# Two transformer blocks on eight cores: fewer idle matmuls on TensorE, more of them ahead of the first transpose

## The edit

`WARM` goes from 3 to 6. In the string `TENSOR` the characters of the real steps stay in the same order. The thirteen `f` behind the first transpose (the first `0`) become six, the one and the three around the first tile's scores become two and three, and all later `f`, from the one behind the next `cd1` on, are gone. The strings of the other engines are unchanged.

```diff
-WARM = 3
+WARM = 6
...
 TENSOR = (
-    "0fffffffffffff00cd1f0fff0cd1f0c01001ffff1fff0dfff00f0w00w10f1fff1ff0ww0010w0wwwww01100g111010010000001001100100010010001"
-    "h00000001100111110110110111111011010001011011111f01110ffffff0f1fff10100f01ff11f1100ff10fffff1ffffffffffffffff1fff1fff01f"
-    "00g111f1100fffffffffff101000fffff000101h1011110111111110101")
+    "0ffffff00cd1ff0fff0cd10c0100110d000w00w10110ww0010w0wwwww01100g111010010000001001100100010010001h00000001100111110110110"
+    "11111101101000101101111101110011010001111100101110100g1111100101000000101h1011110111111110101")
```

## What the kernel has to compute

```python
x = _layernorm(x + L0_attn(x))            # one head with rotary, 64 positions
x = _layernorm(x + L0_xattn(x, ctx))      # 16 heads of 8
x = _layernorm(x + L0_ffn(x))             # one head, then 8 experts 128 -> 512 -> 128, all weighed by a softmax
x = _layernorm(x + L1_attn(x))            # 16 heads, band of 64 positions each way
x = _layernorm(x + L1_xattn(x, ctx))      # 16 heads, inner norms, gelu
x = _layernorm(x + L1_ffn(x))             # 8 experts 128 -> 256 -> 128 (silu), two of them weighed per token
```

## Where the time went without the edit

| | before |
|---|---|
| time, median of 3 runs | 121.44 us (121.24 to 121.55) |
| the profiled execution's own time | 121.19 us |
| span of the profiled core (core 1) | 119.4 us; all cores 118.8 to 119.4 |
| mean granted TensorE clock of the cores | 0.992 to 0.999 |
| TensorE matmuls busy (page, 1314 of them) | 109.9 us, 92% of the span |
| of these, idle matmuls of line 415 | 97, 16.5 us |
| VectorE, ScalarE, GpSimd busy | 83.0, 60.3, 52.9 us |

### Profiler output for the unedited kernel

The page is one execution under the profiler, slowest core; times in us unless marked ns, Lnnn a source line. Parts: engine busy times, 40 slices in busy tenths (PEclk is TensorE's granted clock), DMA queues, the critical chain, the costliest instruction groups (busy, mean ns, idle before and its releaser), DMA issues.

```text
span 119.3 us, 3495 instructions; the slowest of 8 cores (118.8 to 119.4 us)
## 1 busy us (share of the span) xinstructions
PE 109.9 (92%) x1314; PEld 89.7 (75%) x1314; DVE 83.0 (70%) x286; ACT 60.3 (51%) x164; POOL 52.9 (44%) x89
## 2 busy tenths in 40 slices
PE   4799999999999999999999999899998999999940
PEld 0586756765799988998799986587675987899930
DVE  0229989934937664655692748985769788899991
ACT  4002332541058657977866854666579773423400
POOL 8200499999507879786924790310300103000012
PEclk9999999999999999999999999999999999999999
DMA  3999999999920000000000000000000000000001
GB/s 98 211 224 317 316 345 348 310 335 352 357 102 0 8 3 0 5 0 5 0 0 5 0 0 8 0 0 5 0 3 0 5 0 0 5 0 3 5 0 44
DMA packets 2481, 10.21 MB, mean 86 GB/s; under 512 B 408, under 2 KB 1056, under 8 KB 1568
## 3 DMA queue, kind: packets, MB, share of 16 engines
q1 hardware_dynamic: 2464, 9.98, 26.5%
HBM read 9.84 MB, written 0.13 MB: 84 GB/s over the span
## 4 chain that ended last, share of the span: by engine, by line
PE 64%; DVE 22%; issue 4%; ACT 4%; DMA 3%; POOLq 1%; POOL 0%; DVEq 0%
PE bank L404 8%; PE bank L648 7%; PE bank L407 5%; PE bank L415 5%; PE bank L409 5%; PE bank L408 5%; PE bank L547 5%; DVE probs L970 3%; DVE mx L968 3%; PE bank L697 3%; PE bank L419 3%; DVE ys L1026 3%; PE bank L530 3%; DMA head<-in_head 3%; PE bank L447 2%
## 5 line engine op out<-in xcount | busy, mean ns | idle before, releaser
L1196 POOL TENSOR_TENSOR wmix<-wmix 128x512 f16<-128x512 f32 (+1 forms) x24 | 23.8, 996 | 5.0 <-ACT wmix L862 4.1
L407 PE MATMUL bank<-x,wmix 128*128 128x128 f16 x128 | 23.7, 219 | 0.0
L409 PE MATMUL bank<-x,wmix 128*128 128x128 f16 x128 | 23.7, 219 | 0.0
L408 PE MATMUL bank<-x,wmix 128*128 128x128 f16 x128 | 23.7, 219 | 0.0
L1214 POOL TENSOR_TENSOR rstd<-ve,half 128x1 f32<-128x1 f32 x8 | 4.6, 575 | 35.8 <-DVE ve L884 35.8
L415 PE MATMUL bank<-idle 128*128 128x256 f16 x97 | 16.5, 294 | 0.0
L1210 POOL TENSOR_TENSOR h<-h 128x256 f16<-128x256 f32 x16 | 10.7, 672 | 12.9 <-ACT h L811 12.8
L407 PEld LDWEIGHTS bank<-x,wmix 128*128 128x128 f16 x128 | 12.7, 99 | 0.6 <-DVE x L1014 0.2
L408 PEld LDWEIGHTS bank<-x,wmix 128*128 128x128 f16 x128 | 12.5, 98 | 0.3
L409 PEld LDWEIGHTS bank<-x,wmix 128*128 128x128 f16 x128 | 12.5, 98 | 0.0
L415 PEld LDWEIGHTS bank<-idle 128*128 128x128 f16 x97 | 10.1, 107 | 2.8 <-issue 1.3
(11 more groups left out here) (194 smaller groups left out, 249.4 us busy)
## 6 DMA issues: line engine op xcount, KB each, us to landing
wmix<-in_wmix SPq DMA_DIRECT2D x7, 1024.0 KB, 15.9
watt<-in_watt SPq DMA_DIRECT2D x1, 900.0 KB, 18.9
watt<-in_watt SPq DMA_DIRECT2D x1, 584.0 KB, 7.1
watt<-in_watt SPq DMA_DIRECT2D x2, 256.0 KB, 3.5
head<-in_head SPq DMA_DIRECT2D x1, 192.0 KB, 3.0
cs<-in_ctx SPq DMA_DIRECT2D x1, 128.0 KB, 4.3
out<-head SPq DMA_DIRECT2D x2, 64.0 KB, 1.5
head<-in_head SPq DMA_DIRECT2D x1, 93.5 KB, 4.2
```

The lines of the kernel that those rows point to most:

```text
L407: mm(out, left(0), right(0), start=first, stop=False, skip_group_check=check)
L408: mm(out, left(0), right(1), start=False, stop=False, skip_group_check=check)
L409: return mm(out, left(1), right(0), start=False, stop=last, skip_group_check=check)
L1196: g.tensor_tensor(wmix[:, 1, at], wmix32[:, at], wmix[:, 0, at], ALU.subtract).then_inc(*lo_by_pool.done(n))
```

## Forecast, written ahead of the run

The prediction took TensorE to set the pace at the start, where the change acts. It summed 121.4 - 1.2 - 0.2 = 120.0 us and predicted 120.1 us, 119.0 to 122.3 us, with 0.66 for faster.

## On the chip

Slower: a run takes 1.7% more time than it did.

| | before | after |
|---|---|---|
| time, median | 121.44 us (121.24 to 121.55) | 124.75 us (122.70 to 126.92, 4 runs) |
| ratio | | 1.0166 (95% interval 1.0124 to 1.0207): slower |
| the profiled execution's own time | 121.19 us | 122.70 us |
| spans of the cores | 118.8 to 119.4 us | 118.0 to 120.8 us |
| mean granted clock of the cores | 0.992 to 0.999 | 0.946 to 0.986 |

The profiled execution is the fastest of the four; in the other three the slowest core had a mean granted clock of 0.914, 0.927 and 0.928 and a span of 125.1, 122.2 and 123.6 us. The forecast was 120.1 us, faster.

The account below looks back on a forecast made before the run.

Parts of the forecast that it names:

- 1.2 us gained at the start: Fewer idle matmuls after the first transpose: projections start at about 5.3 us instead of 6.69, 1.2 us of 1.4 reaching the end.
- 0.2 us by idle matmuls removed later: Later idle matmuls mostly end just as the awaited operand arrives; 0.2 us in the sum for dropping them.
- a fall of the clock that it held for less likely: At least one core falls to 1.2 GHz in 82.33 to 85.35 us; time about 122.8 us; 0.24 for slower.
- the rotated weights to be ready: At the start, the rotated weights that the projections need are written by 4.79 us, before the projections begin.
- no transfer on the way to the first mixture: From projections to first mixture only projections, exponentials and norms wait on each other, so most of 1.4 us arrives.
- a sooner clock: At the start, continuous TensorE work from 1.18 us may raise the clock sooner, worth some tenths of a us.
- real matmuls interrupt the quiet: From 82.33 to 85.35 us two real matmuls, 0.49 us, remain; they were the reason to hold a clock fall less likely.
- the only long stretch left that sparse: Only 82.33 to 85.35 us, where 21 idle matmuls stood, was claimed to be so sparse after the change.
- real matmuls fill over half of the time: Everywhere outside 82.33 to 85.35 us, real matmuls were claimed to keep TensorE busy over half of the time.
- some 3 us: After a clock fall at 82.33 to 85.35 us, about 3.5 us of matmuls take up to twice as long, on the path.
- 0.1 to 0.3 us: Gain claimed from dropping all the later idle matmuls, which mostly end just as the awaited operand arrives.

## Looking back

### Why the prediction was wrong

It forecast 120.1 us, from 1.2 us gained at the start, 0.2 us by idle matmuls removed later, and a fall of the clock that it held for less likely. The kernel became slower: 124.75 us, a ratio of 1.0166.

**The main cause.** Without the 80 later idle matmuls the chip takes TensorE's clock from 2.4 to 1.2 GHz where real matmuls are sparse, and the work behind runs at half the speed. In the profiled execution of the changed kernel all eight cores fell between 82 and 89 us, two of them also near 18 us and a third also near 73 us, where none of the kernel before fell before its matmuls were over. With the new start alone and all 80 kept the kernel took 120.06 us, against 121.05 us for the kernel before on that chip. With the new start and only the 62 idle matmuls from 54 us on removed it took 121.78 us, with only the 18 between 9 and 27 us removed 121.46 us. Their ratios to the kernel before are 0.9932, 1.0049 and 1.0034, so the start gave 0.8 us and the two removals cost 1.4 and 1.2 us, each known to 0.5 us at best. That adds up to -0.8 + 1.4 + 1.2 = +1.8 us, and the ratio of the whole change says 2.0 us. The sum takes the two falls as independent. The medians give more, 1.7 and 1.4 us for the removals and 3.3 us for the whole; the whole has four executions only, from 122.70 to 126.92 us, and for the longer three no trace shows where the clock fell.

**The start was right in its mechanism and nearly in its size.** The prediction said that thirteen idle matmuls of 213 ns kept the projections waiting although their operands were there, and forecast them at 5.3 us instead of 6.69, with 1.2 us left at the end. Seven cores began them at 5.1 to 5.8 us, and the start alone gave 1.0 us by the medians, 0.8 us by the ratio. Core 7, the slowest, began at 6.02 us: its transpose waited for its input until 4.18 us, and the rotated weights, which the projections need, were written at 5.88 us. The forecast took the rotated weights to be ready and saw no transfer on the way to the first mixture. But with seven idle matmuls fewer the projections waited up to 0.86 us for the rotation on other cores, and with the new start alone the slowest core waited 1.07 us for a transfer of weights at 9.91 us.

The tenths that the prediction hoped for from a sooner clock came on seven cores and not on the eighth. Equal matmuls show the clock up at 4 to 7 us on seven cores of the changed kernel, where all cores of the kernel before had it at 7.9 to 10 us; on core 7 it came only near 10 us, and took back the 0.7 us gained ahead of its projections, so that 0.1 us was left at the first mask product. What gives a core 1.3 to 2.3 us counts only as far as the slowest gets it.

**The step that failed: "I hold that for less likely, since real matmuls interrupt the quiet."** They did not keep the clock up. On core 3 two matmuls begin at 80.98 us, and the next at 83.48 us after a wait of 2.01 us for VectorE; in 81 to 84 us TensorE was busy for 0.80 us of 3. The granted clock of the next 3 us was 0.66, and sixteen score matmuls took 1.16 us instead of 0.69. The Trainium skill, "TensorE: Matmul & The Clock Gate", section "HAM oscillation — how this bites in real kernels", describes a kernel whose waits for transfers between bursts of matmuls let the clock go cold each time. The trace shows the same between two attention stages, but here the longest wait was the 2.01 us for VectorE, and the matmuls behind it did not stop the fall.

**The second failed step: the stretch from 82.33 us on was "the only long stretch left that sparse".** The chip also took the clock at 17 to 21 us on two cores, around the first exponentials of the two tiles, where a core waits 0.52, 0.39 and 0.28 us between short matmuls. Core 7 was busy for 2.31 us of 3 from 15 to 18 us, and had a granted clock of 0.50 from 21 to 24 us. So the prediction's mark for the rest of the kernel, that real matmuls fill over half of the time, was no safe one, and this stretch had to be in the sum with a chance of its own.

**A size that was off.** Had the clock fallen, some 3 us were to be lost at once. The late fall costs a core less, 0.4 to 1.4 us in the changed kernel (from the first product of the first mixture's down projection to the first of the second's it takes 55.3 to 56.1 us, not 54.7 to 54.9), and in the kernel with only the late ones removed 0.6 to 1.9 us. VectorE and the waits for it set part of that stretch, which may be why it is less than forecast; no run tests this. The early fall costs 1.2 to 2.0 us (11.9 and 12.1 us from the first mask product to the shared bias product, where the undisturbed cores take 10.1 to 10.7). What makes it dear is that one of eight cores is enough: their latest sets the time. With only the 18 early ones removed, seven of eight executions had a core with a mean clock of 0.967 or less, and the eighth was the fastest.

**What the later idle matmuls cost.** The prediction gave their removal 0.1 to 0.3 us. With 37 of the 80 out, and 43 kept in the sparse stretches at 16 to 20, 71 and 83 us, the ratio to the kernel before was 0.9927, with all kept it was 0.9932. So no gain shows from taking them out. That does not make the 37 useless: without them seven of ten executions had a core with a mean clock of 0.957 to 0.986, each time the slowest one, and one execution took 123.22 us; with them no core was under 0.988 in five executions. No trace shows where these clocks fell, and the two kernels ran on different chips.

### What to carry to other kernels

Before idle matmuls are taken out, list each stretch in which TensorE would wait between short matmuls, not only the emptiest one, and put a chance of a falling clock to each of them; on several cores, count it once per core, as the slowest one is the time. Keep idle work in those stretches first: 43 of 80 returned the whole loss by the ratio, though single cores still showed lower clocks than with all 80. Look at the clock of every core in every execution, not at one profile, before calling a stretch safe. Idle matmuls ahead of a step that has its operands cost their full time, above all at the start, where each takes 213 ns (the 1.2 GHz level) and not 110.

### What the runs showed of the hardware

- The clock falls with matmuls still coming. In the changed kernel it fell on all eight cores behind a stretch in which TensorE was busy for 0.6 to 1.2 us of 3, and on two of eight behind one with 1.8 and 2.3 us of 3. Other cores with 1.9 to 2.1 us of 3 there (15 to 18 us) kept theirs, and so did core 3 with 1.72 us from 93 to 96 us.
- The same program's cores differ. Within one execution of the changed kernel the late fall begins 82 us into the span on some cores and after 88 us on another, and the early one hits two of eight. The Trainium skill, "TensorE: Matmul & The Clock Gate", section "What's actually happening", says that the chip's look at TensorE's activity runs free of the kernel's start; the spread over the cores agrees with that.
- The start shows the same: the six idle matmuls behind the first transpose took 1.49 us on core 7 and 0.82 us on core 0. On core 0 the clock had risen by then, at 4 us, and on core 7 it rose near 10 us, though the same list of matmuls ran on both.
- The granted clock of the profile reads 1.00 over the first 9 us, although idle matmuls of 256 columns come every 213 ns there and every 110 ns later. In the first stretch the duration of equal matmuls is to be read and not that row.
